# One core, cross-attention with a ternary feed-forward: another order of the work at both ends of the kernel

**Trace summary.** How to read it: one execution, slowest core, us unless ns; L and a number is a source line. 1 busy time by engine, 2 the same in 40 slices (tenths; PEclk the granted TensorE clock), 3 DMA queues, 4 the chain that set the end, 5 groups by cost and what they waited for, 6 DMA issues and landing times.

```text
span 626.4 us, 12150 instructions
## 1 busy us (share of the span) xinstructions
PE 563.6 (90%) x4576; PEld 273.6 (44%) x4576; DVE 510.6 (82%) x1024; ACT 402.3 (64%) x618; POOL 446.9 (71%) x349
## 2 busy tenths in 40 slices
PE   2889799998989999898989999898989989897994
PEld 1334445453444545444454545344454535444441
DVE  5977779879797978889797988979797986959485
ACT  3877694866858485775848485675848477281751
POOL 4675669496786959587685949688695958466674
PEclk9899999999999999999999999999999999998998
DMA  8961762857659293866749492785839374534215
GB/s 307 295 152 66 132 189 54 236 102 230 125 122 224 51 277 60 245 101 175 162 99 223 87 267 60 239 124 126 212 58 273 66 209 63 150 68 115 82 33 168
DMA packets 176010, 94.38 MB, mean 151 GB/s; under 512 B 166609, under 2 KB 167121, under 8 KB 170065
## 3 DMA queue, kind: packets, MB, share of 16 engines
q1 hardware_dynamic: 175952, 93.61, 61.5%
HBM read 38.80 MB, written 16.78 MB: 89 GB/s over the span
## 4 chain that ended last, share of the span: by engine, by line
DVE 31%; PE 27%; ACT 25%; issue 8%; DMA 4%; SPq 3%; POOL 1%; ACTq 0%; DVEq 0%; POOLq 0%
PE ps_proj L362 15%; ACT p L682 8%; DVE att_hilo L943 7%; ACT pT_hi L684 6%; DVE nmax L885 5%; DVE res L892 4%; DVE pT_lo L868 4%; PE ps_proj L496 2%; DVE res L923 2%; DVE att L933 2%; ACT qT_hi L666 2%; SPq L277 2%; PE ps_score L423 2%; ACT ps_tr L704 2%; DVE a L908 2%
## 5 line engine op out<-in xcount | busy, mean ns | idle before, releaser
L362 PE MATMUL ps_proj<-wo_hi,attT 128*128 128x512 f16 x512 | 164.1, 382 | 2.8 <-DVE attT L938 1.5
L362 PE MATMUL ps_proj<-xnT,wq_hi 128*128 128x512 f16 x512 | 153.8, 382 | 2.6 <-DMA xnT<-xn_hilo 2.6
L1184 POOL TENSOR_TENSOR pT_lo<-p,pT_hi 128x1024 f16<-128x1024 f32 x48 | 101.7, 2134 | 53.5 <-ACT pT_hi L684 53.5
L1173 POOL TENSOR_TENSOR xn_hilo<-xn,xn_hilo 128x512 f16<-128x512 f32 x64 | 75.7, 1192 | 42.5 <-ACT xn_hilo L647 42.5
L362 PE MATMUL ps_proj<-xnT,wq_lo 128*128 128x512 f16 x256 | 97.8, 382 | 0.0
L362 PE MATMUL ps_proj<-wo_lo,attT 128*128 128x512 f16 x256 | 97.5, 381 | 0.0
L1191 POOL TENSOR_TENSOR res<-res,bo_b 128x512 f32<-128x512 f32 x64 | 93.8, 1491 | 0.0
L1195 POOL TENSOR_TENSOR res<-res,bias_b 128x512 f32<-128x512 f32 x64 | 79.4, 1269 | 3.5 <-DVE pT_lo L868 2.3
L647 ACT ACTIVATE att_hilo<-att 128x512 f16<-128x512 f32 x45 | 28.4, 630 | 77.1 <-DVE att L933 76.7
L362 PEld LDWEIGHTS ps_proj<-wo_hi,attT 128*128 128x128 f16 x512 | 50.1, 98 | 62.6 <-issue 4.0
L885 DVE TENSOR_REDUCE nmax<-ps_score 128x16 bf16<-128x1024 f32 x64 | 76.3, 1216 | 0.1
(11 more groups left out here) (119 smaller groups left out, 1162.2 us busy)
## 6 DMA issues: line engine op xcount, KB each, us to landing
res<-in_x SPq DMA_DIRECT2D x16, 1024.0 KB, 5.8
x_in<-in_x SPq DMA_DIRECT2D x15, 1024.0 KB, 7.3
out_x<-res SPq DMA_DIRECT2D x15, 1024.0 KB, 5.2
x_in<-in_x SPq DMA_DIRECT2D x2, 512.0 KB, 4.7
y<-in_L_xattn_Wq SPq DMA_DIRECT2D x1, 1024.0 KB, 8.0
pT_hi<-in_L_ffn_ternary_weight SPq DMA_DIRECT2D x1, 1024.0 KB, 5.8
att<-in_L_xattn_Wo SPq DMA_DIRECT2D x1, 1024.0 KB, 7.8
attT<-att_hilo SPq DMA_TRANSPOSE x45, 3.0
```

The lines of the kernel that those rows point to most:

```text
L362: last = pe.matmul(dst, lhsT, rhs, start=k0 and n == 0, stop=k1 and n == len(pairs) - 1)
L1173: gp.tensor_tensor(xn_hilo[:, t, 1, :], xn[:, t % 2, :], xn_hilo[:, t, 0, :], ALU.subtract).then_inc(xn_split, 1)
L1184: gp.tensor_tensor(pT_lo[:, 2 * c:2 * c + 2, :].rearrange("p a n -> p (a n)"), p32[:, c % 2, :], pT_hi[:, 2 * c:2 * c + 2, :].rearrange("p ...
```

**Timings so far.**

| what | value |
|---|---|
| time, median of 3 runs | 628.89 us |
| the profiled execution's own time | 628.31 us |
| its span | 626.4 us |
| TensorE matmul busy | 563.6 us, 90% |
| VectorE busy | 510.6 us, 82% |
| ScalarE busy | 402.3 us, 64% |
| GpSimd busy | 446.9 us, 71% |
| TensorE matmul busy in 560 to 570, 570 to 580, 580 to 590, 590 to 600 us | 9.18, 6.05, 10.00, 7.94 us |
| granted clock in the same four stretches | 1.00, 0.83, 1.00, 1.00 |
| TensorE matmul busy in 50 to 60, 60 to 70, 70 to 80, 80 to 90 us | 9.88, 8.03, 7.71, 10.00 us |
| the transposing transfers of attention output, issue to landing, median | 3.0 us |

**Computes.**

```python
# x (8, 1024, 512), ctx (8, 64, 256), 16 heads of 32; all float32
x = x + tanh(g_xattn) * attention(layernorm(x), ctx)
x = x + tanh(g_ffn) * ffn(layernorm(x))

def attention(q, kv):                     # Wq, Wk, Wv, Wo with biases
    qh, kh, vh = heads(q @ Wq + bq), heads(kv @ Wk + bk), heads(kv @ Wv + bv)
    p = softmax(qh @ kh.T / sqrt(32))     # over 64 keys
    return concat(p @ vh) @ Wo + bo

def ffn(y):                               # w_int in {0, 1, 2}
    y_int = clip(round(y / scale), -127, 127)
    return (y_int * scale) @ (w_int - 1).T + bias
```

**Modification.** On VectorE, in step 14 the last two divisions come ahead of the low parts and of the last two feed-forward sums, which move behind the maxima of group 15; the low probabilities of group 15 are all formed by VectorE (before: three of the four by GpSimd). On TensorE, the scores of group 15 come ahead of more of the output projections of group 14, and two products with the values come between the halves of the last of those. On ScalarE, at the start of the kernel, two tiles of group 2 are normalised between the copies of the attention tiles of group 0 instead of ahead of them.

```diff
--- before.py
+++ after.py
@@ -430,8 +430,8 @@
                 else:
                     pe.wait_ge(p_hi_ready, C * s + t + 3)
                 if t == 0:
-                    pe.wait_ge(p_ready, (C - 1) * (s + 1))
-                    pe.wait_ge(p_last_ready, s + 1)
+                    pe.wait_ge(p_ready, (C - 1) * min(s + 1, G1))
+                    pe.wait_ge(p_last_ready, s + 1 if s < G1 else G1 + C)
                     pe.wait_ge(vb_ready, 64 * (b + 1))
                 ts = slice(t * P, (t + 1) * P)
                 for p in range(PAIRS):
@@ -614,22 +614,24 @@
             score_for_max(G1, B1, 1, 1)
             project_out(G0, G1, 0, range(0, 2))
             score_for_max(G1, B1, 1, 2)
+            project_out(G0, G1, 0, range(2, C))
             score_for_max(G1, B1, 1, 3)
-            project_out(G0, G1, 0, range(2, C))
             transpose_max(G1)
-            project_out(G0, G1, 1, range(0, 2))
             score(G1, B1, 1, 0)
             score(G1, B1, 1, 1)
+            score(G1, B1, 1, 2)
+            project_out(G0, G1, 1, range(0, 2))
+            score(G1, B1, 1, 3)
             project_out(G0, G1, 1, range(2, C))
-            score(G1, B1, 1, 2)
-            project_out(G0, G1, 2, range(0, 2))
-            score(G1, B1, 1, 3)
-            project_out(G0, G1, 2, range(2, C))
-            project_out(G0, G1, 3)
-            for t in range(T):
-                apply_v(G1, B1, 1, t)
-                if t >= 2:
-                    transpose_att(G1, t - 2)
+            project_out(G0, G1, 2)
+            project_out(G0, G1, 3, range(0, 2))
+            apply_v(G1, B1, 1, 0)
+            apply_v(G1, B1, 1, 1)
+            project_out(G0, G1, 3, range(2, C))
+            transpose_att(G1, 0)
+            apply_v(G1, B1, 1, 2)
+            transpose_att(G1, 1)
+            apply_v(G1, B1, 1, 3)
             project_out(G1, G, 0)
             transpose_att(G1, 2)
             transpose_att(G1, 3)
@@ -672,7 +674,9 @@
 
             def probabilities(s, c):
                 act.wait_ge(scored, C * s + c + 1)
-                if c >= 2:
+                if c >= 2 and s == G1:
+                    act.wait_ge(p_last_ready, s + c - 1)
+                elif c >= 2:
                     act.wait_ge(p_ready, (C - 1) * s + c - 1)
                 elif has(s - 1):
                     if c == 0:
@@ -804,15 +808,18 @@
             normalise(2, 0, 1)
             high_xn(2, 1)
             high_qT(1, 3)
-            normalise(2, 0, 2)
-            high_xn(2, 2)
-            normalise(2, 0, 3)
-            high_xn(2, 3)
             for n in range(2):
                 act.wait_ge(wt_transposed, n + 1)
                 copy(wt_T[:, n:C:2, :], ps_tr[:, n, :].bitcast(BF16).rearrange("p (m d) -> p m d", m=2)
                      ).then_inc(wt_ready, 1)
-            high_attention(0)
+            high_attT(0, 0)
+            high_att(0, 1)
+            normalise(2, 0, 2)
+            high_xn(2, 2)
+            high_att(0, 2)
+            normalise(2, 0, 3)
+            high_xn(2, 3)
+            high_att(0, 3)
             run_steps(step)
 
             max_rows(G1)
@@ -863,10 +870,10 @@
                     dve.wait_ge(x_loaded[slot], 16 * b1)
                 V.bn_stats(st1[:, t, :], x_in[:, slot, t, :]).then_inc(st1_done, 1)
 
-            def low_p_last(s):
-                dve.wait_ge(p_hi_ready, C * (s + 1))
-                V.tensor_tensor(pT_lo[:, PAIRS - 2:PAIRS, :].rearrange("p a n -> p (a n)"), p32[:, (C - 1) % 2, :],
-                                pT_hi[:, PAIRS - 2:PAIRS, :].rearrange("p a n -> p (a n)"),
+            def low_p_last(s, c=C - 1):
+                dve.wait_ge(p_hi_ready, C * s + c + 1)
+                V.tensor_tensor(pT_lo[:, 2 * c:2 * c + 2, :].rearrange("p a n -> p (a n)"), p32[:, c % 2, :],
+                                pT_hi[:, 2 * c:2 * c + 2, :].rearrange("p a n -> p (a n)"),
                                 ALU.subtract).then_inc(p_last_ready, 1)
 
             def shift1(g, slot):
@@ -981,6 +988,10 @@
                 divide(s, 1)
                 low_attT(s, 0)
                 add_ffn(s - 1, 1 - slot, 1)
+                if s == G0:
+                    divide(s, 2)
+                    divide(s, 3)
+                    return
                 low_att(s, 1)
                 divide(s, 2)
                 add_ffn(s - 1, 1 - slot, 2)
@@ -1112,13 +1123,21 @@
             row_max(G1, 1)
             row_max(G1, 2)
             row_max(G1, 3)
-            for t in range(T - 1):
-                attention_of(G0, 0, t)
-            low_p_last(G1)
-            attention_of(G0, 0, T - 1)
+            for t in range(1, T):
+                low_att(G0, t)
+            add_ffn(G0 - 1, 1, 2)
+            add_ffn(G0 - 1, 1, 3)
+            low_p_last(G1, 0)
+            attention_of(G0, 0, 0)
+            low_p_last(G1, 1)
+            attention_of(G0, 0, 1)
+            low_p_last(G1, 2)
             variance2(G0, 0)
+            low_p_last(G1, 3)
+            attention_of(G0, 0, 2)
             divide(G1, 0)
             divide(G1, 1)
+            attention_of(G0, 0, T - 1)
             variance2(G0, 1)
             shift2(G0, 0)
             divide(G1, 2)
@@ -1279,8 +1298,6 @@
                 tiles = yq[:, first:last, :].rearrange("p t d -> p (t d)")
                 gp.tensor_scalar(tiles, tiles, QB, -QB, ALU.min, ALU.max).then_inc(yq_ready, 1)
 
-            for c in range(C - 1):
-                low_p(G1, c)
             bias_x(G1, B1, 1, 0)
             bias_x(G1, B1, 1, 1)
             rsqrt2(G0, 0)
```

**Effect.** Slower: a run takes 1.1% more time than it did.

The change makes the kernel slower: 636.01 us, the median of four runs (634.15 to 638.76), against 629.09 us before. The ratio is 1.011, with a 95% interval of 1.007 to 1.0149.

A forecast was written before the change was run, and what follows sets the result against it. The prediction took VectorE to set the pace at the end and ScalarE's order to cost time at the start. It summed 628.9 + 4.2 (start) - 2.3 (ending) = 630.8 us, range 627.2 to 633.6.

The forecast's parts named there:

- the ending: Last groups: divisions and maxima first let the last group's output projection begin near 596.0 instead of 598.34, 2.3 us gained.
- the start: ScalarE order at the kernel's start: the second output projection waits for a late attention transfer, 4.2 us lost.
- That the start costs time, and how: Start: xn's second transfer leaves near 72.3, the first attention transfer behind it near 74.3, and the second output projection waits.
- the term for the clock: Start: an idle TensorE may lose its clock, as at the end, for about 0.7 us.
- The wait for a maximum: Start: about 0.7 us of the second output projection's delay hides a wait for a maximum.
- That the delay is carried: Middle steps: TensorE is idle only about 2 us in 34, so the start's delay of 4.2 us stays lost.
- what holds that scale: Ending: GpSimd's additions, hardly earlier than 590.85 behind group 15's load, hold the second norm's scale, ahead of VectorE's third division.
- The forecast of slower: Whole kernel: chance 0.47 of slower, against 0.30 for within 0.3% and 0.23 for faster.

The follow-up runs named there:

- the ending alone: The change with its ScalarE order at the start undone, against the kernel before: 629.39 us, ratio 0.9993 [0.9977, 1.001].

**Why the prediction was wrong, and where the time went.**

The main cause of the measured 6.9 us (1.1%) is the order of ScalarE's work at the start of the kernel. With that order alone changed, the kernel took 635.56 us against 629.47, 6.1 us slower; with the rest of the change alone it took 629.39, ratio 0.9993 [0.9977, 1.001]. The two sum to 6.0, inside the interval of the whole change (4.4 to 9.4 us). Of the prediction two things failed: the ending, forecast to gain 2.3 us, gained nothing, and the start was put at 4.2 us and cost 6.1.

- **That the start costs time, and how: right.** The prediction said that the fourth tile of group 2 is normalised late, so its transfer leaves near 72.3 us (its low part was there at 72.3), that the attention transfers wait behind it in the queue (first at 74.40, forecast 74.3), and that TensorE's second output projection waits for them. Putting the first two attention transfers ahead of it in the queue, with ScalarE's late order kept, brought 635.56 down to 631.07 us, so the place in the queue is 4.5 of the 6.1 us. In that run the third projection began 0.48 us late, behind a maximum that GpSimd's later additions held up, and most of its products started 0.43 us apart after an idle time of 2.59 us.
- **The size of the start: 4.2 us forecast, 6.1 measured; the term for the clock failed.** The second output projection began 4.75 us late, where 4.2 was forecast. The wait for a maximum that this hides, with the products around it, was 0.78 us, forecast 0.7. The slow products behind the wait were forecast at 0.7 us and cost 1.62. From the start of its first product to that of its last the second projection took 82.23 - 78.24 = 3.99 us against 75.86 - 73.49 = 2.37 before, 1.62 us more: most of its products started 0.43 us apart, at the lower level (1.2 GHz), after an idle time of 6.43 us; before, products started 0.215 us apart. The Trainium skill, "TensorE: Matmul & The Clock Gate", section "Wait — 56ns, not 53.3ns?", gives 426.7 and 215.7 ns from start to start of products of 512 columns at the two levels; this trace agrees. Together 4.75 + 1.62 - 0.78 = 5.6 us, which is what the maxima of step 2 show.
- **That the delay is carried: right, but it grew, which the prediction did not have.** It was 5.60 us at step 2 and 6.47 at step 14, most of the growth in one step of 36.70 us where the others took 35.7. The same step took 36.69 us with the start's order alone (the profiled execution of that run, the slowest of its four, lost 2 us more in an earlier step) and 36.68 with the other order in the queue as well, and near 35.7 in the three kernels with the old order at the start. In each of the three long ones TensorE stood idle about 1 us (1.23, 1.11, 0.93) ahead of products with the transposed input of the feed-forward, in the last two for the transfer that brings it. So this belongs to the start's loss; why that transfer was late in this one step was not tested.
- **That the ending gains 2.3 us: this step failed.** The maxima did begin 4.6 us earlier (4.4 forecast), and GpSimd's additions no earlier (590.94, relative to the steps ahead, against 590.85), as forecast. But the last projection of group 14 then ended no earlier than before. The last maximum was done 4.1 us earlier; against that, 1.5 us went to the two products with the values that the new order puts ahead of the projection's end, 1.1 us to two waits of TensorE that half a projection had filled before (0.78 us for the transposed maxima, 0.36 for the probabilities), and 1.4 us to the first two scores, whose products started 0.43 us apart, where it was 0.22 before. These make 4.0 of the 4.3 us that were used up. The kernel before had its own slow stretch, from 574 to 577 us, while VectorE took the maxima, and TensorE still waited 0.70 us for the last of them; in the new order the slow stretch lay behind the maxima, where nothing hid it, and the prediction had no term for that. The last group's first projection began 0.8 us earlier instead of 2.3. Behind an idle time of 2.89 us, where it had been 1.50, that projection too ran at the lower level for a part (granted clock 0.83 in 600 to 610 us), 4.2 us instead of 2.6, and gave back more than was gained.
- **Why TensorE idled there.** VectorE took a variance and then a scale of the second norm of group 14 ahead of the third division of group 15. The prediction named GpSimd, late behind the load of group 15, as what holds that scale. That is half of the matter: after the change VectorE waited 0.88 us to take the variance, until ScalarE's last sum of squares was there at 600.61 us, and GpSimd's part for the scale was there at 600.58. ScalarE's sum hangs on the last projection of group 14, which ended no earlier. The variance itself, two elements a partition, took 1.20 us while an addition ran on GpSimd, where it is 0.16 at other places; the kernel before had such a case of 1.24 us here too, so that is no part of the difference. With the third division and the low part that feeds the projection put first, the ending was 626.35 us instead of 629.39; the idle time fell from 3.02 to 0.88 us and the projection from 4.44 to 2.75 us.

The sum of the prediction, 630.8 us, was thus short by 1.9 us at the start and by 2.2 at the end; 0.2 is the kernel before, 629.09 us and not 628.9, and 0.9 remain that neither part alone showed, less than the medians can tell apart. The measured 636.01 lies above the range. The forecast of slower was right; the range was too narrow for two terms that both leaned on the clock.

**What to carry to other kernels.**

A queue that is served in program order makes every transfer as late as the latest input of the transfers ahead of it: when an order on one engine is changed, list what its outputs feed in each shared queue and what stands behind them there, and price a new idle time of TensorE with the slow products behind it as well. (The Trainium skill, "DMA: Bandwidth & Descriptors", section "Silent corruption: two transposing streams in flight at once", states that transposing transfers issued from two engines can corrupt each other when in flight together; no run here shows it, and the remedy tried here keeps one queue and changes its order.)

An engine's earlier start is only worth what the next in-order engine lets through: work that feeds TensorE goes ahead of work that waits for a slow chain of its own.

**What the runs showed of the hardware.**

The cost of the slow products behind idle times was larger than expected: 1.6 us in the second projection at the start. After the 6.43 us wait the granted clock of 70 to 80 us was 0.74 and of 80 to 90 us 0.92; after the 2.89 us wait at the end, 0.83 for 600 to 610 us. An idle time of 0.88 us ahead of the same projection, in the run with the division first, left the clock at 1.00 for 590 to 600 us and for 600 to 610 us. In the run with the other queue order, after 2.59 us of idle time and one short score, the third projection at the start began at the upper level, and most of its products, from about 78.6 us on, started 0.43 us apart.

A VectorE instruction of two elements a partition took 1.20 us at 600.65 us, just behind the start of an addition on GpSimd at 600.55, and 0.16 us elsewhere; with the ending alone one took 1.22 us (addition at 594.53, instruction at 594.60) and one 0.17 us just ahead of the addition. That the addition is the cause was not tested.
